# A second attention with its feed-forward: side work dealt out anew over 16 steps, constants loaded one stage earlier

## The chip, the cores and the metric

One core of a Trainium2 chip runs the whole program. The metric is the device time of one execution in microseconds; the kernel before took 1070.32 us in the median of three runs (1059.16 to 1071.33). The engines are called PE (TensorE, matmuls), DVE (VectorE), ACT (ScalarE), POOL (GpSimd) and SP (SyncE, which here only starts DMA transfers). Each works through its own list of instructions strictly in order and waits on semaphores for the others.

## The reference

Two transformer layers over 8 sequences of 256 tokens with 128 features. The first has an attention with relative positions and a mixture of experts; the second, which the change is about, has a causal attention with 16 heads of 8 features and a feed-forward part with weights and activations rounded to four bits:

```python
Q, K, V = (heads of content @ Wq, @ Wk, @ Wv)
alpha = softmax(Q K^T / sqrt(8))              # over all keys
alpha = where(causal, alpha, 0)               # cut after the softmax
Y = alpha V

def fp4_quant_dequant(x):                     # blocks of 16
    scale = max(max(abs(xb)) / 6.0, 1e-12)
    return grid(abs(xb / scale)) * sign(xb) * scale

h = layernorm(x) * (1 + ca) + sa;  x = x + ga * attention(h)
h = layernorm(x) * (1 + cb) + sb
x = x + gb * fp4_linear(silu(fp4_linear(h, w_gate)) * fp4_linear(h, w_up), w_down)
```

## The kernel before

The program runs in stages: setup, first attention, routing, `experts`, and `attention_causal`, which holds the second layer whole. `experts` leaves its rows in DRAM; the second layer gathers them, adds them to X and goes on.

`attention_causal` treats a sequence (index q, 0 to 7) as a unit of 16 heads. A head is one step g; the list of every engine is written by a loop over the steps, and a job belongs to the step `NH*q + offset`. The offsets (TAKE, STATS, XN, PROJ, OUT, FSTATS, QIN, FFN_IN, GATED, QMID, FFN_MID, FIN and so on) are numbers in the code, and within a step the order of the code holds. So a step mixes jobs of several sequences: the projections of a later one, the heads of the present one, the feed-forward of an earlier one.

Every step has the same main work for one head i:

- `scores` (PE, L1389, runs S_LEAD = 13 steps ahead) multiplies queries and keys into one of three score banks; `row_max` (DVE, L1759, L_negmax) takes the row maxima.
- After 8 heads `max_parts` (POOL, L1569 to L1575) splits the maxima into three bf16 parts, `max_rows` (PE, L1403) turns them into bank B, ACT copies them to M (L1660) and spreads them into eight heads' rows of Q9 (`spread_rows`, L1667, two copies of 4 heads). The maximum is so subtracted inside the next matmul.
- `turned_scores` (PE, L1414) computes the scores with keys on the partitions into one of two T banks; `exponent` (ACT, L1674) makes L_pT of them, into a ring of 8; `mask` (POOL, L1561) makes the cut copy L_pT_masked.
- Every fourth step `mix` (PE, L1432 and L1436) multiplies four heads with V and with ones (for the sums) into the O bank.

Once per sequence come the jobs at the side: `gather` (POOL, L1524), `share_first` (ACT, L1616), `take_up` (DVE), scale and add (POOL, L1529 and L1531), the norm (DVE, POOL, then ACT's `normed`, L1624), the projections in five parts through bank A (`project`, PE, and ACT's copies), three casts to bf16 parts that SP sends to DRAM and reads back as the rows of Q9 and K9 (`place_parts`); after the last mix ACT copies the O bank to L_oT (L1680), PE turns it back (`turn_back`, L1448), DVE divides (`outputs`), POOL scales and adds, a second norm follows, DVE rounds hn (`rounding`, nine operations of 256 columns), then ffn_in, gate (L1465), tanh, `twice_silu`, up (L1471), `gated`, a rounding of ffn_mid (nine operations of 704 columns, ending at L1796), `ffn_mid` (PE, L1481, and ACT's copies mT, L1700), `ffn_down` (L1488), `finish` (DVE, L1829), `result` (POOL) and `store` (SP). Banks 6 and 7 serve projections, max_rows, turn_back and feed-forward in turn, each with waits on whoever used them last.

At the start of the stage SP loads three weights, the causal mask, ones_in and six tails of K9 and Q9; the first gather is issued by POOL at the same time.

Of the kernel before, what the change touches and what calls it, by code (L numbers as in the profile page):

```python
# [12 lines left out]
F32 = mybir.dt.float32  # L13
# [3 lines left out]
ALU = mybir.AluOpType  # L17
# [113 lines left out]
def program(nc, t, out):  # L131
    with ExitStack() as ctx:
# [32 lines left out]
        experts(nc, t, mem, banks, ew)  # L165
        attention_causal(nc, t, mem, banks, out)
# [905 lines left out]
def experts(nc, t, mem, banks, ew):  # L1072

    with ExitStack() as ctx:
# [25 lines left out]
        def _(sp):  # L1100
# [4 lines left out]
            for e in range(2):  # L1105
                tokens(e, e)
            with sp.Fori(1, E // 2) as i:
# [104 lines left out]
def attention_causal(nc, t, mem, banks, out):  # L1212

    with ExitStack() as ctx:  # L1214
# [3 lines left out]
        def sem(name):  # L1218
# [13 lines left out]
        var, rstd, shift = sb("L1_var", [P, TB]), sb("L1_rstd", [P, TB]), sb("L1_shift", [P, TB])  # L1232
# [5 lines left out]
        Q9 = sb("Q9", [M_ROW + 3 * MG, 3, NH, S], BF16)  # L1238
        K9 = sb("K9", [M_ROW + 3 * MG, 3, NH, S], BF16)
# [4 lines left out]
        pT = sb("L1_pT", [P, 8, 4, P])  # L1244
        pM = sb("L1_pT_masked", [P, 8, 2, P])
# [5 lines left out]
        fvar, frstd, fshift = sb("ffn_var", [P, TB]), sb("ffn_rstd", [P, TB]), sb("ffn_shift", [P, TB])  # L1251
        hqT = sb("hqT", [P, TB, P])
        gate, mid = sb("ffn_gate", [P, TB, FI]), sb("ffn_mid", [P, TB, FI])
        size, step = sb("ffn_size", [P, TB * FI]), sb("ffn_step_size", [P, TB * FI])
        amax, qinv = sb("ffn_amax", [P, TB * FI // QBLK]), sb("ffn_qinv", [P, TB * FI // QBLK])
# [4 lines left out]
        S_bank, T_bank, O_bank, B_bank = (banks[0], banks[1], banks[5]), banks[2:4], banks[4], banks[7]  # L1260
        NS = len(S_bank)
        A_bank, F_bank = banks[6], (banks[7], banks[6])
# [4 lines left out]
        w_in, tails_in = sem("L1_w_in"), sem("L1_tails_in")  # L1267
# [11 lines left out]
        mparts_ready, m_full, m_copied, m_ready = (  # L1279
            sem(n) for n in ("L1_mparts_ready", "L1_m_full", "L1_m_copied", "L1_m_ready"))  # L1280
        turned_done, exp_done, masked, mix_done = (
            sem(n) for n in ("L1_turned_scores_done", "L1_exp_done", "L1_masked", "L1_mix_done"))
# [16 lines left out]
        STEPS = range(-40, NH * B + 44)  # L1299
# [9 lines left out]
        X_of = lambda q: X[:, TB * q:TB * q + TB, :]  # L1309
        G_of = lambda kind, q: G[:, kind, q:q + 1, :].broadcast_to([P, TB, P])  # L1310

        TAKE, STATS, XN, PROJ = -31, -29, -27, -26
        GATHER = -39
        M_AT = 5
        OUT, FSTATS, FNORM, QIN, FFN_IN, GATED, QMID, FFN_MID, FIN = 17, 20, 21, (23, 27), 28, 32, (32, 36), 37, 39

        @block.sync
        def _(sp):
            def place_parts(q):
# [7 lines left out]
                if q >= 3:  # L1327
                    sp.wait_ge(turned_done, NH * (q - 2))
# [13 lines left out]
            for dst, src in ((Wq, "L1_Wq"), (Wk, "L1_Wk"), (Wv, "L1_Wv"), (causal, "causal"), (ones_in, "ones_in")):  # L1342
                sp.dma_start(dst[:], t[src]).then_inc(w_in, 16)
            for n in range(3):
                sp.dma_start(K9[9 * DH:, n, :, :].rearrange("p h s -> p (h s)"), t["pick_max"]).then_inc(tails_in, 16)
                sp.dma_start(Q9[9 * DH:M_ROW, n, :, :].rearrange("p h s -> p (h s)"), t["pick_max"][0:M_ROW - 9 * DH]).then_inc(tails_in, 16)
            for q in range(B + 3):
                if q < B:
                    place_parts(q)
                if q >= 3:  # L1350
                    store(q - 3)
# [573 lines left out]
```

## Time and profile before

| | us |
|---|---|
| median of three runs (lowest, highest) | 1070.32 (1059.16, 1071.33) |
| the profiled execution | 1062.08 |
| its span, first to last instruction | 1060.3 |
| busy in the span: PE, DVE, ACT, POOL | 783.3, 549.4, 436.6, 309.8 |
| begin of the second layer (SP's first load of it) | 658.08 |

The profiled execution's own time is 1.8 us over its span. Busy shares are averages over stages of different kinds; what the second layer's time is made of has to be read inside that stage, from 658 us to the end. The profile gives the granted clock of TensorE as a share of its full 2.4 GHz.

### The profile page before, as it was taken

Reading aid. Unit: us, or ns where it says so; the run is one execution under the profiler, and the core shown is the slowest. Engines: PE = TensorE matmul, PEld = TensorE weight load, DVE = VectorE, ACT = ScalarE, POOL = GpSimd, SP = SyncE. Lnnn points to the kernel's source line nnn. Section 1 sums busy time; section 2 is a strip of 40 time slices with the busy share of each in tenths; the row PEclk is TensorE's granted clock in tenths of the full one; section 3 lists DMA queues with packets and bytes.
Section 4 is the critical chain, followed back from the end, with each engine's and each line's share of the span. In section 5 each row is a group of like instructions: output and inputs, shape, how many; then the busy total and the mean of one; then the engine's idle time right before and its main releaser. Section 6 shows DMA issues by size and latency. Waiting matters only on the chain. (4 is left out here: it accounts for less than half of the span.)

```text
span 1060.3 us, 29528 instructions
## 1 busy us (share of the span) xinstructions
PE 783.3 (74%) x11835; PEld 578.8 (55%) x11835; DVE 549.4 (52%) x1307; ACT 436.6 (41%) x1129; POOL 309.8 (29%) x448
## 2 busy tenths in 40 slices
PE   2289989798988989895189996157668667677643
PEld 1168778577776878684167775024435435444432
DVE  1448565546464565676422333035565665666653
ACT  0155636454544545442033331136545445454410
POOL 0410102020201111107500001236765666545720
PEclk7589989899897989896589998558888787797875
DMA  8241101101010101001222331433112022020000
GB/s 256 59 168 13 17 9 16 12 14 12 13 13 10 18 7 16 10 9 55 92 79 64 101 109 54 73 103 80 42 47 75 15 62 71 5 65 7 6 6 5
DMA packets 111734, 49.95 MB, mean 47 GB/s; under 512 B 77335, under 2 KB 104730, under 8 KB 110874
## 3 DMA queue, kind: packets, MB, share of 16 engines
q1 hardware_dynamic: 101954, 36.00, 14.2%
q10 hardware_dynamic: 7600, 7.88, 2.2%
q0 software_dynamic: 2048, 4.20, 1.5%
q8 instruction: 96, 1.57, 0.6%
q14 instruction: 36, 0.29, 0.1%
HBM read 34.40 MB, written 13.66 MB: 45 GB/s over the span
## 5 line engine op out<-in xcount | busy, mean ns | idle before, releaser
L688 ACT ACTIVATE probs<-bank,negmax 128x256 f32<-128x256 f32 x256 | 118.6, 471 | 62.3 <-DVE negmax L764 53.6
L1759 DVE TENSOR_REDUCE L_negmax<-bank 128x2 f32<-128x512 f32 x128 | 87.9, 691 | 104.3 <-PE bank L1389 102.9
L764 DVE TENSOR_REDUCE negmax<-bank 128x2 f32<-128x512 f32 x128 | 87.5, 684 | 84.7 <-PE bank L497 84.3
L530 PE MATMUL bank<-VT,pT 128*32 128x64 f32 (+1 forms) x7168 | 122.5, 216 | 1.9 <-DVE om L772 1.6
L695 ACT ACTIVATE pT<-bank 128x512 f32<-128x512 f32 x128 | 76.5, 598 | 106.0 <-PE bank L507 105.9
L530 PEld LDWEIGHTS bank<-VT,pT 128*32 128x32 f32 x7168 | 104.8, 112 | 25.1 <-issue 23.7
L1561 POOL TENSOR_TENSOR L_pT_masked<-L_pT,causal 128x256 f32<-128x256 f32 x128 | 98.0, 777 | 26.4 <-ACT L_pT L1674 26.0
L491 PE MATMUL bank<-keys,Qc 64*128 64x256 f32 x512 | 79.2, 431 | 23.8 <-DMA Qr<-queries_dram 15.8
L497 PE MATMUL bank<-EK,Qr 128*128 128x128 f32 (+1 forms) x512 | 93.6, 330 | 0.0
L497 PEld LDWEIGHTS bank<-EK,Qr 128*128 128x128 f32 x512 | 77.4, 205 | 23.4 <-issue 23.4
L507 PE MATMUL bank<-ident,probs 128*128 128x128 f32 x512 | 84.0, 289 | 1.6 <-ACT pT L695 1.3
L1674 ACT ACTIVATE L_pT<-bank 128x512 f32<-128x512 f32 x128 | 73.8, 596 | 14.4 <-PE bank L1414 13.8
L1414 PE MATMUL bank<-Q,K 120*128 120x256 bf16 x256 | 55.6, 305 | 30.6 <-ACT L_pT L1674 29.4
L772 DVE TENSOR_TENSOR om<-bank,pick 128x192 f32<-128x192 f32 x128 | 45.3, 354 | 49.9 <-PE bank L530 46.1
L507 PEld LDWEIGHTS bank<-ident,probs 128*128 128x128 f32 x512 | 62.7, 148 | 7.7 <-ACT probs L688 2.0
L777 DVE TENSOR_REDUCE o<-om 128x16 f32<-128x192 f32 x128 | 64.4, 503 | 4.4
L491 PEld LDWEIGHTS bank<-keys,Qc 64*128 64x128 f32 x512 | 47.7, 200 | 33.4 <-issue 22.7
L1389 PE MATMUL bank<-K,Q 96*128 96x256 bf16 x256 | 57.3, 313 | 7.5 <-DMA K<-qk_parts_dram 7.5
L598 POOL TENSOR_TENSOR route_rstd<-route_var,half_neg 128x2 f32<-128x2 f32 x16 | 11.2, 697 | 170.6 <-DVEq L809 143.2
L1202 DVE TENSOR_TENSOR hT<-silu_gate,bank 128x320 f32<-128x320 f32 x64 | 30.6, 487 | 56.5 <-PE bank L1135 45.8
L1171 ACT ACTIVATE silu_gate<-bank 128x320 f32<-128x320 f32 x64 | 27.2, 437 | 61.5 <-PE bank L1132 55.3
L688 ACT ACTIVATION_READ_ACCUMULATOR probs<-bank,negmax 128x1 f32 x256 | 51.5, 201 | 0.0
(235 smaller groups left out, 1329.2 us busy)
## 6 DMA issues: line engine op xcount, KB each, us to landing
Q<-qk_parts_dram SPq DMA_DIRECT2D x16, 288.0 KB
K<-qk_parts_dram SPq DMA_DIRECT2D x48, 96.0 KB
Qr<-queries_dram SPq DMA_DIRECT2D x256, 4.0 KB
G<-mod_rows_dram SPq DMA_DIRECT2D x2, 2048.0 KB, 9.2
W_sb<-in_W12T SPq DMA_DIRECT2D x8, 512.0 KB, 4.4
qk_parts_dram<-qk_parts SPq DMA_DIRECT2D x8, 384.0 KB, 2.7
expert_in<-zeros ACTq DMA_DIRECT2D x8, 320.0 KB, 3.4
xe<-expert_in SPq DMA_DIRECT2D x8, 320.0 KB, 3.0
```

What stands on the lines that cost most here:

```text
L491: pe.matmul(S_bank[(u + s) % 4][:, jj * S:(jj + 1) * S], Qc[rows, j, :, :].rearrange("p q h -> p (q h)"), keys[rows, par, j // 4, :], star ...
L497: mm = pe.matmul(S_bank[(u + s) % 4][:, jj * S + lo:jj * S + hi], Qr[:, par, s, j, :, :].rearrange("p q h -> p (q h)"), EK[:, 240 - QB * j ...
L507: mm = pe.transpose(PT_bank[:, n * P:(n + 1) * P], probs[:, u % 4, jj, c * P:(c + 1) * P], ident[:])
L530: mm = pe.matmul(O_bank[u % 2][rows, jj * P + at:jj * P + at + (QT * DH if at else 64)], pT[:, u % 2, jj, c, rows], vals, start=(n == 0 an ...
L688: a = act.activation(probs[:, u % 4, jj, :], S_bank[u % 4][:, jj * S:(jj + 1) * S], ACT.Exp, bias=negmax[:, u % 4, jj:jj + 1], accum_out=s ...
L695: act.activation(pT[:, u % 2, :, :, :], PT_bank[:].rearrange("p (j c n) -> p j c n", j=2, c=2), ACT.Identity).then_inc(pT_ready, 1)
L764: dve.tensor_reduce(negmax[:, u % 4, :], S_bank[u % 4][:].rearrange("p (j n) -> p j n", j=2), AX.X, ALU.max, negate=True).then_inc(max_don ...
L777: dve.tensor_reduce(o8[:, par, s, j:j + 2, :], om[:, u % 2, :, :].rearrange("p j (g d) -> p j d g", d=DH), AX.X, ALU.add).then_inc(summed, 1)
L1389: mm = pe.matmul(S_bank[i % NS][:, c * S:(c + 1) * S], Q9[0:M_ROW, q % 3, h, c * P:(c + 1) * P], K9[0:M_ROW, q % 3, h, :], start=True, sto ...
L1561: pool.tensor_tensor(pM[:, i % 8, :, :], pT[:, i % 8, 0:4:3, :], causal[:], ALU.mult).then_inc(masked, 1)
L1674: act.activation(pT[:, i % 8, :, :].rearrange("p n d -> p (n d)"), T_bank[i % 2][:], ACT.Exp).then_inc(exp_done, 1)
L1759: dve.tensor_reduce(negmax[:, i // MG % 2, :, i % MG], S_bank[i % NS][:].rearrange("p (c n) -> p c n", c=TB), AX.X, ALU.max, negate=True). ...
```

## The change

Everything that the side work of a sequence does stays; its steps, its banks and some of its pieces change.

- The buffers of the weights, mask, ones_in, Q9 and K9 are made before `experts` (`causal_buffers`), and their 11 loads are issued by SP in `experts` behind the first two token loads.
- S_LEAD goes from 13 to 15, MIX_LAG from 5 to 4; the score banks go from three to two; banks 5 and 7 serve turn_back and the first half of the feed-forward, bank 6 the projections, mid and down; in the last sequence the score banks serve the feed-forward.
- `max_rows` no longer uses bank B: it takes its place in the sequence of the two T banks (`next_t_bank`, `units_through`, `rows_through`), so that exponents and M copies free the T banks in one count, t_read.
- The ring of L_pT grows from 8 to 12; one `mask` instruction handles two heads; `mix` is cut into four parts, one per step, the sums first.
- The side jobs get new steps. A job that needs another engine's result mostly stands one or two steps behind it; ACT's copies come after the exponent of the step that follows the matmul. The sequences 5, 6 and 7 have tables of their own (DRAIN5, DRAIN6).
- `ffn_mid` goes through bank A in two halves. Each rounding has work buffers of its own. The norm's negated mean is made by DVE, not by POOL. The scale and the add of a residual are two steps; so are the two modulations.

```diff
+            for k, w in causal_in["W"].items():
+                sp.dma_start(w[:], t[f"L1_{k}"]).then_inc(causal_in["w_in"], 16)
...
-        S_bank, T_bank, O_bank, B_bank = (banks[0], banks[1], banks[5]), banks[2:4], banks[4], banks[7]
+        S_bank, T_bank, O_bank, A_bank = banks[0:2], banks[2:4], banks[4], banks[6]
...
-        S_LEAD, T_LEAD, EXP_LEAD, MIX_LAG = 13, 2, 1, 5
+        S_LEAD, T_LEAD, EXP_LEAD, MIX_LAG = 15, 2, 1, 4
...
+        def units_through(i):
+            return i + 1 + min((i + 2) // MG + 1, 2 * B)
+
+        def rows_through(m):
+            return max(MG * m + M_STEP + T_LEAD + 1, 0) + m + 1
...
+        STEADY = dict(out=20, back=22, att=23, scale=25, stats=28, norm=30, hn=32, modulate=33, qin=(38, 41), ffn_in=42, gate=44,
+                      silu=45, up=46, gated=47, qmid=(48, 54), mid=56, down=61, fin=62)
...
+            def next_t_bank(n):
+
+                if n > 2:
+                    pe.wait_ge(t_read, n - 2)
+                return T_bank[(n - 1) % 2]
...
-                if m >= 3 and m % 2:
-                    pe.wait_ge(read_out, (m - 3) // 2 + 1)
-                elif m >= 6:
-                    pe.wait_ge(fy_ready, m // 2 - 2)
-                elif m:
-                    pe.wait_ge(m_copied, m)
+                bank = next_t_bank(rows_through(m))
...
-                pool.tensor_tensor(pM[:, i % 8, :, :], pT[:, i % 8, 0:4:3, :], causal[:], ALU.mult).then_inc(masked, 1)
+                at = i % RING
+                pool.tensor_tensor(pM[:, at:at + 2, :, :], pT[:, at:at + 2, 0:4:3, :],
+                                   causal[:].unsqueeze(1).broadcast_to([P, 2, 2, P]), ALU.mult).then_inc(masked, 1)
```

Where the steps move instructions, three places show it. First PE's list in a full turn, at the feed-forward's middle (ffn_mid, mT) of one sequence, where L_xn belongs to a later one. Before:

```order
L1432 MATMUL bank<-L_pT_masked,L_V 32x128 x4
L1432 MATMUL bank<-L_pT,L_V 32x128 x4
L1432 MATMUL bank<-L_pT_masked,L_V 32x128 x4
L1436 MATMUL bank<-L_pT,ones_in 32x256 x8
L1481 MATMUL bank<-ident,ffn_mid 128x128 x2
L1481 MATMUL bank<-ident,ffn_mid 96x128
L1481 MATMUL bank<-ident,ffn_mid 128x128 x2
L1481 MATMUL bank<-ident,ffn_mid 96x128
L1414 MATMUL bank<-Q,K 128x256 x2
L1389 MATMUL bank<-K,Q 128x256 x2
L1363 MATMUL bank<-ident,L_xn 128x128 x2
L1488 MATMUL bank<-WdT,mT 128x128 x6
```

The same place in the list of the change:

```order
L1475 MATMUL bank<-L_pT_masked,L_V 32x128 x8
L1447 MATMUL bank<-Q,K 128x256 x2
L1422 MATMUL bank<-K,Q 128x256 x2
L1462 MATMUL bank<-L_pT,ones_in 32x256 x4
L1520 MATMUL bank<-ident,ffn_mid 128x128 x2
L1520 MATMUL bank<-ident,ffn_mid 96x128
L1447 MATMUL bank<-Q,K 128x256 x2
L1422 MATMUL bank<-K,Q 128x256 x2
L1462 MATMUL bank<-L_pT,ones_in 32x256 x4
L1520 MATMUL bank<-ident,ffn_mid 128x128 x2
L1520 MATMUL bank<-ident,ffn_mid 96x128
L1447 MATMUL bank<-Q,K 128x256 x2
```

A whole mix and both halves of ffn_mid stood in one step; now a part of a mix and half an ffn_mid stand in each, and down and the projection of L_xn have moved to other steps. Second, ACT's list behind a copy of L_oT in a full turn (L_max_rows is M, qk_parts are the casts, Q the spread rows). Before:

```order
L1680 ACTIVATE L_oT<-bank 128x512
L1674 ACTIVATE L_pT<-bank 128x512 x2
L1660 ACTIVATE L_max_rows<-bank 24x256
L1667 ACTIVATE Q<-L_max_rows 24x1024
L1674 ACTIVATE L_pT<-bank 128x512
L1667 ACTIVATE Q<-L_max_rows 24x1024
L1674 ACTIVATE L_pT<-bank 128x512
L1624 ACTIVATE L_xn<-X,L_shift,L_rstd 128x128 x2
L1624 ACTIVATE hn<-X,ffn_shift,ffn_rstd 128x128 x2
L1700 ACTIVATE mT<-bank 128x256
L1701 ACTIVATE mT<-bank 96x128
```

Behind the same copy in the change:

```order
L1731 ACTIVATE L_oT<-bank 128x512
L1724 ACTIVATE L_pT<-bank 128x512
L1709 ACTIVATE L_max_rows<-bank 24x256
L1724 ACTIVATE L_pT<-bank 128x512
L1676 ACTIVATE qk_parts<-bank 128x2x256
L1716 ACTIVATE Q<-L_max_rows 24x1024
L1724 ACTIVATE L_pT<-bank 128x512
L1701 ACTIVATE L_V<-bank 128x4x4x8 x2
L1724 ACTIVATE L_pT<-bank 128x512
L1716 ACTIVATE Q<-L_max_rows 24x1024
L1724 ACTIVATE L_pT<-bank 128x512 x2
L1750 ACTIVATE mT<-bank 128x256
```

Two norms and the mT copies stood between two exponents; now one or two copies stand there. Third, PE's list near its end, where the last heads are mixed (the gate, WgT, and the up, WuT, are those of sequence 6, L_oT that of sequence 7). Before:

```order
L1465 MATMUL bank<-WgT,hqT 128x352 x2
L1471 MATMUL bank<-WuT,hqT 128x352 x2
L1432 MATMUL bank<-L_pT_masked,L_V 32x128 x4
L1432 MATMUL bank<-L_pT,L_V 32x128 x4
L1432 MATMUL bank<-L_pT_masked,L_V 32x128 x4
L1436 MATMUL bank<-L_pT,ones_in 32x256 x8
L1448 MATMUL bank<-ident,L_oT 128x128 x4
L1481 MATMUL bank<-ident,ffn_mid 128x128 x2
```

The same place in the change:

```order
L1475 MATMUL bank<-L_pT,L_V 32x128 x4
L1496 MATMUL bank<-ident,hn 128x128 x2
L1520 MATMUL bank<-ident,ffn_mid 128x128 x2
L1520 MATMUL bank<-ident,ffn_mid 96x128
L1475 MATMUL bank<-L_pT_masked,L_V 32x128 x8
L1502 MATMUL bank<-WgT,hqT 128x352 x2
L1527 MATMUL bank<-WdT,mT 128x128 x6
L1487 MATMUL bank<-ident,L_oT 128x128 x4
L1508 MATMUL bank<-WuT,hqT 128x352 x2
```

Gate and up of sequence 6 stood ahead of the last mix; now the gate of sequence 6 and the down of sequence 5 stand between the last mix and the turning back of its outputs, and the up stands behind that.

## Rows read from the trace of the kernel before

**Rows 1.** Timeline: three copies of L_oT (start us, us, engine, line)
```profile
745.66 0.57 ACT L1680 ACTIVATE L_oT<-bank 128x512 f32<-128x512 f32 x1
...
777.90 0.60 ACT L1680 ACTIVATE L_oT<-bank 128x512 f32<-128x512 f32 x1 [1.17 <-PE bank L1436]
...
947.87 0.60 ACT L1680 ACTIVATE L_oT<-bank 128x512 f32<-128x512 f32 x1 [1.75 <-PE bank L1436]
...
1017.05 0.60 ACT L1680 ACTIVATE L_oT<-bank 128x512 f32<-128x512 f32 x1 [5.33 <-PE bank L1436]
```

**Rows 2.** Busy time of each engine in two stretches: four full turns, and the end
```profile
core 0: us, PE busy (x) PEld busy (x) DVE busy (x) ACT busy (x) POOL busy (x), PEclk, DMA share, GB/s
778.00:948.00 170.00, 119.45 (x1091) 76.15 (x1089) 105.17 (x217) 83.96 (x167) 102.88 (x160) 0.81 0.16 46
1017.00:1060.00 43.00, 15.71 (x50) 10.54 (x50) 19.99 (x41) 4.52 (x14) 6.34 (x9) 0.56 0.02 6
```

**Rows 3.** Waits in the four full turns, 778 to 948 us (total us, times, longest)
```profile
DVE L_negmax L1759 <- PE bank L1389: 55.8, 26, 5.7
...
PE bank L1403 <- POOL L_max_parts L1575: 17.6, 8, 3.5
...
PE bank L1414 <- ACT L_pT L1674: 13.8, 12, 1.7
...
PE bank L1363 <- ACT mT L1701: 8.3, 4, 2.3
PE bank L1481 <- DVE ffn_mid L1796: 7.1, 4, 1.8
```

**Rows 4.** Groups in the same four turns (count, busy us, mean ns, idle before)
```profile
L1796 DVE TENSOR_TENSOR hn<-ffn_size,ffn_amax 128x256 f32<-128x256 f32 x4 | 3.8, 954 | 0.0
...
L1561 POOL TENSOR_TENSOR L_pT_masked<-L_pT,causal 128x256 f32<-128x256 f32 x64 | 50.2, 793 | 11.5 <-ACT L_pT L1674 11.3
...
L1674 ACT ACTIVATE L_pT<-bank 128x512 f32<-128x512 f32 x64 | 37.2, 597 | 5.7 <-PE bank L1414 5.5
```

**Rows 5.** The same columns as rows 2, while the first gather is under way
```profile
666.00:668.00 2.00, 0.00 (x0) 0.00 (x0) 0.00 (x0) 0.00 (x0) 0.00 (x0) 0.50 1.14 164
```

**Rows 6.** Timeline of the stage's start
```profile
662.70 0.95 POOL L1524 DMA_INDIRECT Y<-expert_out,slot  x1 [0.30 <-issue]
675.40 0.69 ACT L1616 ACTIVATE y<-Y,share 128x128 f32<-128x128 f32 x2 [12.86 <-DMA Y<-expert_out,slot]
...
685.06 0.94 POOL L1524 DMA_INDIRECT Y<-expert_out,slot  x1 [0.30 <-issue]
...
690.04 0.69 ACT L1616 ACTIVATE y<-Y,share 128x128 f32<-128x128 f32 x2
...
697.20 1.99 PE L1389 MATMUL bank<-K,Q 96*128 96x256 bf16 x8 [7.53 <-DMA K<-qk_parts_dram]
...
708.92 0.19 POOL L1569 CAST L_max_parts<-L_negmax 128x16 bf16<-128x16 f32 x1 [6.70 <-DVE L_negmax L1759]
...
714.16 1.08 ACT L1674 ACTIVATE L_pT<-bank 128x512 f32<-128x512 f32 x2
```

**Rows 7.** Timeline of the stage's end, from the last row maximum
```profile
988.15 0.69 DVE L1759 TENSOR_REDUCE L_negmax<-bank 128x2 f32<-128x512 f32 x1
...
1030.89 0.42 DVE L1829 TENSOR_TENSOR ffn_y<-bank,G 128x256 f32<-128x256 f32 x1 [1.67 <-PE bank L1488]
...
1034.01 0.42 DVE L1796 TENSOR_TENSOR hn<-ffn_size,ffn_amax 128x256 f32<-128x256 f32 x1
...
1035.65 2.71 PE L1465 MATMUL bank<-WgT,hqT 128*128 128x352 f32 x4 [0.47 <-ACT hqT L1686]
...
1044.11 0.89 DVE L1785 TENSOR_REDUCE ffn_amax<-ffn_mid 128x44 f32<-128x704 f32 x1
...
1049.61 0.89 DVE L1796 TENSOR_TENSOR ffn_mid<-ffn_size,ffn_amax 128x704 f32<-128x704 f32 x1
...
1053.17 2.93 PE L1488 MATMUL bank<-WdT,mT 128*128 128x128 f32 x12 [1.07 <-ACT mT L1701]
```

More of the change, by code:

```diff
@@ L1069, in _, with experts @@
                     do()
-def experts(nc, t, mem, banks, ew):
+def experts(nc, t, mem, banks, ew, causal_in):
     with ExitStack() as ctx:
@@ L1307, in on, with after @@
             return due(g, at) is not None
[L1309 to L1315, printed above, removed]
+        def after(g, stage, late=0):
+            return [q for q in range(B) if g == NH * q + POST[q][stage] + late]
         @block.sync
@@ L1498, in _ @@
                     scores(g + S_LEAD)
[L1499 to L1517 removed]
+                k, part = divmod(g - MIX_LAG, 4)
+                if 0 <= k < NU // 4:
+                    mix(k, part)
+                if (g - M_STEP) % MG == 0 and 0 <= (g - M_STEP) // MG < 2 * B:
+                    max_rows((g - M_STEP) // MG)
+                for k in range(5):
+                    if on(g, PROJ[k]):
+                        project(due(g, PROJ[k]), k)
+                for q in after(g, "back"):
+                    turn_back(q)
+                for q in after(g, "ffn_in"):
+                    ffn_in(q)
+                for q in after(g, "gate"):
+                    ffn_gate(q)
+                for q in after(g, "up"):
+                    ffn_up(q)
+                for c in range(TB):
+                    for q in after(g, "mid", c):
+                        ffn_mid(q, c)
+                for q in after(g, "down"):
+                    ffn_down(q)
         @block.gpsimd
@@ new lines, in _ @@
+                for q in after(g, "scale"):
+                    pool.wait_ge(read_out, q + 1)
+                    scale(q, att, GA1, added)
+                for q in after(g, "scale", 1):
+                    add_rows(q, att, added)
+                for q in after(g, "norm"):
+                    norm(q, fvar_ready, fvar, frstd, fshift, hn_ready, frstd_ready, fshift_ready)
+                for n in range(2):
+                    for q in after(g, "modulate", n):
+                        modulate(q, n)
@@ L1608, in _ @@
+                for q in after(g, "fin", 2):
+                    result(q)
         @block.scalar
@@ L1801, in spaced @@
                 steps = between[1] - between[0] + 1
-                return [(NH * q + between[0] + n * steps // len(todo), do) for n, do in enumerate(todo)]
+                return [(NH * q + between[0] + n * steps // len(todo), q, do) for n, do in enumerate(todo)]
             def modulated(q):
@@ L1847, in _ @@
                     moments(X_of(q), stats, mv, var, shift_ready, var_ready, q)
[L1848 to L1851 removed]
+                for q in after(g, "att"):
+                    outputs(q)
+                for q in after(g, "stats"):
                     dve.wait_ge(added, 2 * q + 2)
@@ L1854, in _ @@
                 while quant and quant[0][0] <= g:
-                    quant.pop(0)[1]()
-                if on(g, FIN):
-                    finish(due(g, FIN))
+                    quant.pop(0)[2]()
+                for q in after(g, "fin"):
+                    finish(q)
 def kernel(**inputs):
```

390 lines of the change are left out of this document (195 added, 195 removed).

## The prediction

> **What bounds the kernel now.** I read the page first, for the span and for where each engine is busy; then the stretches of the second attention, the chain of output copies, the waits and the groups inside it, and last its two ends by timeline.
>
> The second attention runs from 658 us to the end at 1060.3 us, 402 us. Its beat is a turn of 16 steps (one sequence, 16 heads), and each turn ends with one copy of the outputs, L_oT. These copies come 32.2 us apart while no feed-forward work is running (745.66 to 777.90) and (947.87 - 777.90) / 4 = 42.5 us apart once it is [rows 1]. In four such turns no engine is full: per turn PE is busy 119.45 / 4 = 29.9 us, DVE 26.3, POOL 25.7, ACT 21.0, at a granted clock of 0.81 [rows 2]. So the turn is set by waits between engines that each run their list strictly in order. What PE stood still for [rows 3], per turn: 4.4 us for the split of the row maxima from POOL, 3.45 us for an exponent that frees a bank, 2.1 us for mT copies that hold bank A, 1.8 us for the rounding of ffn_mid. These are 11.7 of the 12.6 us that PE was not busy. DVE's own 14.0 us (55.8 / 4) is waiting for PE's scores: PE stands, and DVE behind it.
>
> **Change, part 1: the four waits of PE.** (a) Scores now lead by 15 steps and not 13, while max_rows stays at the fifth step before its group, so the last row maximum is two steps older when POOL splits it. Two steps of 2.1 us cover the longest single wait, 3.5 us; I take all 4.4 us, and nothing as the other bound, if POOL comes late with its other work. (b) ffn_mid stands two steps behind the last rounding operation, where it stood one, and bank A passes from mid and down to the projections with two steps between: the rows of PE's list in the section on the change show it. 1.8 + 2.1 = 3.9 us, all of it; half if DVE's rounding runs late. (c) ACT now does its copies after the exponent of a step and one step after the matmul that feeds them, so the exponent is rarely behind a copy that waits (ACT's rows there: between two exponents stands one copy, where up to three jobs stood). I take half of 3.45 us, 1.7; bounds nothing and 3.45. (d) Added: max_rows now takes its turn in the two T banks. Right after it, in one of the two places of a turn, PE's next turned score waits until ACT has copied L_oT (0.60) and done an exponent (0.60), with PE's M rows beside it: I estimate 1.3 us per turn, from nothing (DVE is late anyway) to 2.4 (both places).
>
> One turn: 42.5 - 4.4 - 3.9 - 1.7 + 1.3 = 33.8 us, 2.11 us per step. This is above every engine's busy time of [rows 2], PE's 29.9 being the nearest.
>
> Costed at nothing: two masks become one instruction. Its duration lies between one mask, 0.79 us, and two, 1.59 [rows 4]; I take 1.4, and POOL has 8 us of slack per turn. The additional product on DVE (-mean) and the removed ones on POOL are 0.2 us each, inside the same slack. Three score banks become two: PE may run one step less ahead of DVE, which is a rival below. Mix is cut into four parts of unchanged matmuls.
>
> **Part 2: the start.** Weights, masks and the K9/Q9 tails (11 transfers, six of them large) move from the start of this stage into the experts. Now they fill the DMA engines (share 1.14 at 666 us) [rows 5], and the first gather, last issued at 662.70, lands only at 675.40; the second, issued at 685.06 on empty engines, was there when ACT came for it at 690.04 [rows 6]. So it lands within 5.0 us, and the first would at 667.7: -7.7 us. Behind it, POOL's list now has one gather ahead of adding y1 to X and two ahead of the norm; two of them are not covered by DVE's statistics: 2 x 1.25 (0.95, and 0.30 to issue) = +2.5. From the first scores (697.20) to the split of the first maxima (708.92) it takes 11.7 us, because the second sequence's projections fall between; now their chain starts as the K9 rows land: an estimate of 9, -2.8. Sum -8.0: first exponent at 706.2 for 714.16. In the experts SP issues these transfers while it has only to wait for the first result, and their cover is the whole first expert; I take nothing, and 5 us if a token load is held.
>
> **Part 3: the steps.** Up to L_oT(0) the 18 steps from 714.16 to 745.66 took 1.75 us each; the new list has light steps up to 22: 24 x 1.75 = 42.0. Fifteen more without feed-forward, a little under the 32.2 / 16 = 2.0 of [rows 1], 1.95: 29.3. Then 74 full steps up to the last row maximum, 74 x 2.11 = 156.3. So it ends at 706.2 + 42.0 + 29.3 + 156.3 = 933.8, where it ended at 988.15 + 0.69 = 988.84 [rows 7].
>
> **Part 4: the end gets longer.** From there it took 1060.3 - 988.84 = 71.5 us. Now more is left: feed-forward of sequences 5, 6 and 7, where it was 6 and 7 and a rest of 5. (a) Before the last mix DVE has two roundings of 704 columns (one took 1044.11 to 1050.50, 6.4 us [rows 7]) and two of 256 (4.0 each, an estimate): 20.8 us; with some 4 for outputs, statistics and gate products and two waits of 3 for gate and up of sequence 5 it is about 31, where it was 28.2 up to L_oT(7) [rows 1]: +2.8. (b) turn_back(7) stands behind gate(6) and down(5), 2.71 and 2.93 us in the tail [rows 7], as PE's last rows in the section on the change show, with 0.8 of it beside the copy of L_oT: +4.8. (c) Ahead of the last statistics stand gated(6) and five of the nine roundings of 704 columns, some 4 us, after an up(6) that starts late; POOL's two products before them cover half: +2.0. (d) finish(6) waits for a down that starts later, where it waited 1.67: +2.2. (e) ffn_mid goes through bank A in halves, one more handover: +0.7. Sum +12.5, so 84 us (76 if the clock stays high or (b) overlaps, 92 if not).
>
> **Sum.** 933.8 + 84 = 1017.8 us of span, and 1.8 lie around it (1062.08 - 1060.3): 1019.6, say 1020. The profiled run lies 8 us under the median of the three runs, 1070.32 (1059.16 to 1071.33); 1020 is 4% under the one and 4.7% under the other. A change of 2% is about what a measurement of this kernel can tell from none.
>
> **Rivals.** *The clock rises with the density* (chance 0.15). The 29.9 us hold at 0.81; a denser PE could be granted more, and a turn of 31 us is 74 / 16 x 2.8 = 13 us less: 1007. Against it: the tail shows 0.56 [rows 2], and more of the work moves there.
>
> *Two score banks lock PE and DVE step by step* (0.18). On DVE three jobs now fall into steps 5 to 7 of a turn: the end of one rounding, the attention outputs, the begin of the next. If PE can't run ahead there, three sixteenths of DVE's 26.3 us, 4.9, stand beside PE's 29.9 and the 3.9 of waits that part 1 leaves (33.8 - 29.9): 38.7 us per turn, 74 / 16 x 4.9 = +23: 1043. For it: DVE's 14.0 us of waiting for scores even with three banks.
>
> *POOL's longer masks hold DVE* (0.10). An operation of DVE with two SBUF operands beside a mask took 954 ns in the full turns and 0.42 us alone [rows 4, 7]: 0.53 us lost against a mask of 0.79. Against a pair of 1.4 it would lose 1.1; with ten such operations per turn, 5.7 us more, +26: 1046. It decides only if most of the ten meet a mask. The Trainium skill, SBUF — State Buffer, section "Who interferes with whom", has this as an exclusive lock between VectorE with two SBUF inputs and a GpSimd instruction that reads SBUF, whoever starts first holding it to its end; by that, fewer and longer masks are no better for DVE, and the 954 ns agree with it.
>
> *The other side: ACT becomes the loop that everything waits in* (0.09). If the ten or so copies per turn stay just ahead of the next exponent and each finds its matmul unfinished, each costs the 1.15 us that PE now waits on average for an exponent (13.8 / 12) [rows 3]: +11.5 per turn, 45 us, +53: 1073. It turns the sign at 9 us per turn. Against it: every copy is a step later than its matmul. *The new order doesn't hold back waits at all and only the start gains* would give 1062 - 8 + 12 = 1066; little speaks for that.
>
> **How the numbers follow.** Forecast (turn of 32 to 36 us, 1005 to 1035): 0.48; the rivals as above. The range 992 to 1052 takes in the clock, those at 1043 and 1046 and the tail's bounds, and leaves out the last one and a start or tail at its worst. Faster by over 2% needs less than 1049 beside the median: forecast, clock and over half of those at 1043 and 1046, 0.78; within 2%: 0.15; slower: 0.07.
>
> **What would show it.** L_oT 33 to 35 us apart in the full turns; PE's wait for POOL's split gone and 1 to 2 us per turn on L_pT left; first exponent near 706; 80 us or more from the last row maximum to the end. Wrong if the copies of L_oT stay 40 us apart, with DVE full or with ACT waiting for PE.

## The result, and the profile after

The changed kernel takes 1013.87 us in the median of four runs (1006.39 to 1019.01), the kernel before, beside it, 1068.31: a ratio of 0.950, 95% interval 0.941 to 0.959. The forecast was 1020, the range 992 to 1052. The profiled execution took 1016.14 us, its span is 1014.3.

The copies of L_oT, as in [rows 1], show what became of the beat (timeline of the changed kernel; sequences 0, 1, 2, 4, 5 and 7):

```profile
738.61 0.58 ACT L1731 ACTIVATE L_oT<-bank 128x512 f32<-128x512 f32 x1
766.47 0.60 ACT L1731 ACTIVATE L_oT<-bank 128x512 f32<-128x512 f32 x1
797.07 0.58 ACT L1731 ACTIVATE L_oT<-bank 128x512 f32<-128x512 f32 x1
...
863.82 0.60 ACT L1731 ACTIVATE L_oT<-bank 128x512 f32<-128x512 f32 x1 [0.45 <-PE bank L1475]
...
896.39 0.60 ACT L1731 ACTIVATE L_oT<-bank 128x512 f32<-128x512 f32 x1 [1.84 <-PE bank L1475]
...
965.62 0.60 ACT L1731 ACTIVATE L_oT<-bank 128x512 f32<-128x512 f32 x1 [0.50 <-PE bank L1475]
```

The four turns from the second copy to the sixth take (896.39 - 766.47) / 4 = 32.5 us each, where they took 42.5. But they don't hold the same work: in the kernel before, each of the four has a whole sequence's side work, while in the changed one the first has no ffn_mid and ffn_down yet (these now stand later behind their attention) and the last has no projection to queries and keys any more. The two in between hold everything and take (863.82 - 797.07) / 2 = 33.4 us. The busy times in the four turns, in these two full ones, and in the first part of the tail (columns as in [rows 2]):

```profile
766.50:896.40 129.90, 109.40 (x1063) 59.63 (x1063) 103.72 (x210) 79.59 (x156) 83.54 (x111) 0.89 0.20 57
...
797.10:863.80 66.70, 56.35 (x544) 31.10 (x544) 56.05 (x113) 41.33 (x83) 44.47 (x58) 0.90 0.19 57
...
927.40:965.60 38.20, 23.86 (x255) 12.76 (x251) 27.55 (x51) 14.28 (x31) 17.76 (x20) 0.79 0.02 4
```

In a full turn PE is busy 28.2 us, not 29.9, at a mean granted clock of 0.90, not 0.81; DVE is now busy for as long, 28.0 us. The mean of the four turns is 27.35 us for PE, at 0.89; the rest of the difference is the work that two of them don't hold. The waits in the same four turns, which answer to [rows 3]:

```profile
DVE L_negmax L1812 <- PE bank L1422: 23.8, 25, 2.0
...
PE bank L1496 <- DVE hn L1849: 7.8, 4, 2.9
...
PE bank L1422 <- DVE L_negmax L1812: 7.6, 7, 2.2
...
PE bank L1447 <- ACT L_pT L1724: 4.5, 4, 1.1
```

PE's 17.6 us for the split of the maxima are gone, as are its waits for mT and ffn_mid; the exponents cost 4.5 where they cost 13.8. Two waits are new: 7.8 us at ffn_in (L1496) for DVE's rounding of hn, and 7.6 us at the scores (L1422) for a row maximum that frees one of the two score banks. DVE waits 24 us for scores, not 56.

The start, as in [rows 6]; the stage's first instruction on POOL is now at 656.80, and was at 658.09:

```profile
661.39 0.94 POOL L1565 DMA_INDIRECT Y<-expert_out,slot  x1 [0.30 <-issue]
663.94 0.69 ACT L1664 ACTIVATE y<-Y,share 128x128 f32<-128x128 f32 x2 [6.41 <-DMA Y<-expert_out,slot]
...
679.06 0.37 SPq L1363 DMA_DIRECT2D qk_parts_dram<-qk_parts  x1
...
690.63 0.59 PE L1422 MATMUL bank<-K,Q 96*128 96x256 bf16 x2 [3.91 <-DMA K<-qk_parts_dram]
...
700.04 0.20 POOL L1614 CAST L_max_parts<-L_negmax 128x16 bf16<-128x16 f32 x1
...
706.73 0.60 ACT L1724 ACTIVATE L_pT<-bank 128x512 f32<-128x512 f32 x1
```

And the tail, as in [rows 7]: the last row maximum, ffn_in(5), mid(5), turn_back(7), the last statistics, down(7):

```profile
926.71 0.69 DVE L1812 TENSOR_REDUCE L_negmax<-bank 128x2 f32<-128x512 f32 x1
...
941.66 0.69 PE L1496 MATMUL bank<-ident,hn 128*128 128x128 f32 x2 [7.40 <-DVE hn L1849]
...
961.63 0.90 PE L1520 MATMUL bank<-ident,ffn_mid 128*128 128x128 f32 x3 [5.25 <-DVE ffn_mid L1849]
...
968.80 0.60 PE L1487 MATMUL bank<-ident,L_oT 128*128 128x128 f32 x4
...
975.19 0.49 DVE L1794 BATCH_NORM_STATS2 ffn_stats<-X 128x6 f32<-128x128 f32 x2
...
1007.20 2.93 PE L1527 MATMUL bank<-WdT,mT 128*128 128x128 f32 x12 [0.63 <-ACT mT L1751]
```

From the last row maximum (ends 927.40) to the end it is 86.9 us, 38.2 of them up to L_oT(7); before it was 71.5 and 28.2.

### The profile page after: what moved, and what is told of

It is laid out like the page before. It is cut to its first block and busy times, and to the rows that moved or that the text cites. A ratio compares the mean times of both kernels' runs of the same rounds, so it can differ in the third digit from the quotient of the medians.

```text
span 1014.3 us, 29433 instructions
## 1 busy us (share of the span) xinstructions
PE 782.6 (77%) x11835; PEld 558.8 (55%) x11835; DVE 560.2 (55%) x1323; ACT 437.4 (43%) x1129; POOL 288.9 (28%) x367
## 3 DMA queue, kind: packets, MB, share of 16 engines
q1 hardware_dynamic: 101954, 36.00, 15.1%
## 5 line engine op out<-in xcount | busy, mean ns | idle before, releaser
L547 PEld LDWEIGHTS bank<-VT,pT 128*32 128x32 f32 x7168 | 105.2, 113 | 24.9 <-issue 23.6
L1605 POOL TENSOR_TENSOR L_pT_masked<-L_pT,causal 128x512 f32<-128x512 f32 x64 | 84.5, 1323 | 57.1 <-ACT L_pT L1724 57.0
L524 PE MATMUL bank<-ident,probs 128*128 128x128 f32 x512 | 82.6, 286 | 1.4 <-ACT pT L712 1.2
L1422 PE MATMUL bank<-K,Q 96*128 96x256 bf16 x256 | 57.5, 313 | 16.0 <-DVE L_negmax L1812 11.7
L1447 PE MATMUL bank<-Q,K 120*128 120x256 bf16 x256 | 54.8, 299 | 15.1 <-ACT L_pT L1724 14.4
```

The lines of the kernel that those rows point to most:

```text
L524: mm = pe.transpose(PT_bank[:, n * P:(n + 1) * P], probs[:, u % 4, jj, c * P:(c + 1) * P], ident[:])
L547: mm = pe.matmul(O_bank[u % 2][rows, jj * P + at:jj * P + at + (QT * DH if at else 64)], pT[:, u % 2, jj, c, rows], vals, start=(n == 0 an ...
L1422: mm = pe.matmul(S_bank[i % NS][:, c * S:(c + 1) * S], Q9[0:M_ROW, q % 3, h, c * P:(c + 1) * P], K9[0:M_ROW, q % 3, h, :], start=True, sto ...
L1605: pool.tensor_tensor(pM[:, at:at + 2, :, :], pT[:, at:at + 2, 0:4:3, :], causal[:].unsqueeze(1).broadcast_to([P, 2, 2, P]), ALU.mult).then ...
```

## The experiments

Every kernel was timed beside the kernel before; a ratio is to that one. "Turn" is (sixth copy of L_oT - second copy) / 4, "full turn" (fifth - third) / 2, the two turns that hold a whole sequence's side work in every kernel. The column "start" is from the stage's first POOL instruction to the first exponent, "tail" from the end of the last row maximum to the span's end.

| kernel | us | ratio (95%) | turn | full turn | start | tail |
|---|---|---|---|---|---|---|
| before | 1068.31 | | 42.5 | 42.5 | 56.1 | 71.5 |
| changed | 1013.87 | 0.950 (0.941-0.959) | 32.5 | 33.4 | 49.9 | 86.9 |
| e1 loads back at the stage | 1024.53 | 0.963 (0.959-0.968) | 31.9 | 33.1 | 62.8 | 86.5 |
| e2 lead 13 | 1014.59 | 0.953 (0.950-0.955) | 32.2 | 33.2 | 48.9 | 86.3 |
| e3 before, lead 15 | 1036.25 | 0.971 (0.968-0.975) | 37.4 | 37.7 | 58.1 | 72.7 |
| e4 single masks | 1013.46 | 0.953 (0.951-0.956) | 32.5 | 33.3 | 50.0 | 85.5 |
| e5 copies first | 1018.56 | 0.958 (0.956-0.961) | 33.4 | 34.7 | 50.3 | 87.0 |
| e6 copies in the same step | 1029.22 | 0.967 (0.964-0.970) | 34.1 | 34.6 | 48.8 | 87.1 |
| e7 before, two score banks | 1064.79 | 1.000 (0.997-1.002) | 42.7 | 42.7 | 57.1 | 70.2 |
| e8 gathers held back | 1024.06 | 0.962 (0.956-0.968) | 32.5 | 33.4 | 58.1 | 86.9 |
| e9 other tail | 1002.33 | 0.941 (0.935-0.947) | 32.4 | 33.3 | 49.8 | 75.1 |
| e10 packed side work | 1048.92 | 0.985 (0.980-0.990) | 40.1 | 40.4 | 48.9 | 82.6 |
| e11 second other tail | 1001.08 | 0.941 (0.937-0.945) | 32.3 | 33.3 | 50.0 | 73.7 |
| e12 e11 and hn earlier | 992.64 | 0.933 (0.930-0.936) | 31.4 | 32.1 | 50.2 | 72.7 |

**e1, the start alone.** The 11 loads go back to the head of the second attention's SP list:

```diff
             for e in range(2):
                 tokens(e, e)
-            for k, w in causal_in["W"].items(): ...      # all 11 loads
...
+            for k, w in causal_in["W"].items(): ...      # ahead of place_parts(0)
             for q in range(B + 5):
```

> The new kernel with one part undone: the 11 loads of weights, masks and K9/Q9 tails stand again at the head of the second attention's SP list. Theory (they fill the DMA engines while the first gathers want them): the copy that waits for the first gathers comes about 17 us after the stage's first instruction where it came 7.1, the first exponent about 10 us later (near 717), the turns stay 32 to 33 us, and the kernel takes 1022 to 1026. Rival (the gathers' wait was hidden by other work of the start): the first exponent moves by less than 3 us and the time by less than that.

```profile
674.30 0.69 ACT L1664 ACTIVATE y<-Y,share 128x128 f32<-128x128 f32 x2 [15.37 <-DMA Y<-expert_out,slot]
...
717.22 0.60 ACT L1724 ACTIVATE L_pT<-bank 128x512 f32<-128x512 f32 x1
```

The copy that needs the first gather comes 19.8 us after the stage's begin (654.47), not 7.1; the first exponent 12.9 us later, counted from there; the full turns are the same within 0.3 us, and the kernel takes 10.7 us more. The loads did hold the gathers, and moving them is worth some 11 us.

**e2 and e3, the lead alone, from both sides.** One number each:

```diff
-        S_LEAD, T_LEAD, EXP_LEAD, MIX_LAG = 15, 2, 1, 4
+        S_LEAD, T_LEAD, EXP_LEAD, MIX_LAG = 13, 2, 1, 4
```

> The new kernel with the scores 13 steps ahead again where they are 15; all else stays. Theory (the prediction's largest term: the split of the row maxima came too late by up to 3.5 us twice a turn): PE waits about 13 to 17 us in four full turns for the split again, a turn takes 32.5 + 4.4 = 36.9 us, and the time goes up by some 25 us, to about 1040. Rival (PE had slack by now that takes such a wait in, or the stand still only replaces DVE's lateness): a turn of under 34 us and less than 8 us in all.

```diff
-        S_LEAD, T_LEAD, EXP_LEAD, MIX_LAG = 13, 2, 1, 5
+        S_LEAD, T_LEAD, EXP_LEAD, MIX_LAG = 15, 2, 1, 5
```

> The kernel before with one number changed: scores 15 steps ahead, not 13. Theory (each term of the turn can be had alone): PE's wait for the split goes, a turn falls by 4.4 us from 42.5 to 38.1, and the time by about 25 us, to 1043. Rival (the waits of the turn are one chain; what is taken from one is waited at the next, since the two ends of a step still wait for each other): a turn of over 40.5 us, and a time within 12 us of the one before.

In the kernel before, the lead takes 5.1 us off a turn and 2.9% off the whole. In the changed one its removal costs nothing: 32.2 and 32.5 us, where 36.9 was expected. The waits of e2 (four turns from 765.5):

```profile
POOL L_max_parts L1614 <- DVE L_negmax L1812: 24.5, 8, 3.7
...
PE bank L1496 <- DVE hn L1849: 5.3, 4, 1.4
...
PE bank L1437 <- POOL L_max_parts L1620: 4.2, 4, 1.6
```

PE's wait for the split is back with 1.05 us per turn, not 4.4; the one at ffn_in falls by 0.6, that for exponents from 1.1 to 0.2, the one at the score banks grows by 0.5. The sum of PE's waits stays at 5.0 us per turn: the small wait takes the place of others. POOL waits 24.5 us in front of the split for DVE's last maximum, as it did in the kernel before (35.2 us in its four turns), so in both it is the maximum that is late and not POOL. And of e3 (four turns from 778.5), with its busy times:

```profile
DVE L_negmax L1759 <- PE bank L1389: 40.8, 24, 4.2
...
PE bank L1403 <- DVE L_att L1769: 13.9, 4, 3.8
PE bank L1414 <- ACT L_pT L1674: 12.4, 13, 1.7
```

```profile
778.50:927.90 149.40, 109.94 (x1089) 68.31 (x1088) 105.19 (x217) 83.27 (x166) 102.15 (x161) 0.87 0.19 52
```

The split is no longer waited for, but max_rows (L1403) now waits 3.5 us per turn for DVE's outputs, which hold bank B; the T banks of the change have no such wait. That the turn fell by 5.1 all the same has two halves: PE stands still for 9.9 us of a turn, not 12.6, and is busy for 27.5, not 29.9, with the same matmuls at a clock of 0.87.

**e7, two score banks alone**, in the kernel before:

```diff
-        S_bank, T_bank, O_bank, B_bank = (banks[0], banks[1], banks[5]), banks[2:4], banks[4], banks[7]
+        S_bank, T_bank, O_bank, B_bank = (banks[0], banks[1]), banks[2:4], banks[4], banks[7]
```

> The kernel before with two score banks in place of three; the third is left unused. Theory (the prediction's rival of 0.18, two banks lock PE and DVE step by step): PE waits for row maxima 5 us a turn and more, a full turn goes from 42.5 to 47 us, 1100 in all. Forecast's view (one step less of lead is taken in by the idle time of both): less than 1 us a turn, 1066 to 1074.

Nothing: 42.7 for 42.5 us. The third bank was idle stock, and the rival with 0.18 has no price there. PE's longest wait stays the split:

```profile
PE bank L1403 <- POOL L_max_parts L1575: 16.8, 8, 3.3
```

**e10, the side work packed again.** The banks, the lead, the mix and the late copies of the change, but the side work behind an attention packed into steps 20 to 43, with three bank waits fitted to that:

```diff
+        STEADY = dict(out=20, back=21, att=21, scale=22, stats=23, norm=24, hn=24, modulate=25, qin=(26, 30), ffn_in=31, gate=32,
+                      silu=33, up=34, gated=35, qmid=(35, 39), mid=40, down=42, fin=43)
+        POST = [STEADY] * B
```

> The new kernel with its banks, its lead, its four-part mix and ACT's copies one step late, but with the side work behind a sequence's attention packed as the kernel before had it: outputs, statistics, roundings, feed-forward one right behind the other in steps 20 to 43, not spread over 20 to 62 (three waits of PE for banks fitted to that). Theory (spreading is what brings the turn from 37.4, which the lead alone gave, to 32.5): a turn of 36 to 38 us, 1035 or more less what a shorter end gives back, some 10: 1025 to 1040. Rival (it is the banks: max_rows in the T banks, bank A free of the gate products): a turn of 32 to 33.5 us, and with the shorter end some 1005.

A turn takes 40.1 us, more than the 36 to 38 expected. Four of them (774.2 to 934.5):

```profile
PE bank L1517 <- DVE ffn_mid L1846: 16.9, 4, 4.8
...
PE bank L1419 <- DVE L_negmax L1809: 11.1, 10, 1.7
...
PE bank L1493 <- DVE hn L1846: 10.0, 4, 3.7
...
PE bank L1444 <- ACT L_pT L1721: 4.5, 4, 1.1
```

```profile
774.20:934.50 160.30, 117.07 (x1081) 64.65 (x1081) 117.04 (x217) 80.96 (x159) 88.49 (x112) 0.84 0.16 47
```

PE's four waits are 42.5 / 4 = 10.6 us per turn, for 19.9 / 4 = 5.0 in the changed kernel. In the two full turns it is 40.4 us for 33.4, with PE busy for 29.3 us, not 28.2, and standing for 11.1, not 5.2. So of the 9.1 us that a full turn fell, 7.0 are lost again with this packing, when banks, lead and late copies stay. That is the price of this packing and not a clean price of the dealing: e3 has the dealing of the kernel before and of the change the lead alone, and its full turn of 37.7 us is 2.7 shorter than that of e10. Of the shorter end that was expected, some 10 us, 4 came (82.6 for 86.9).

**e5 and e6, ACT's copies.** In e5 the copies stand ahead of the exponent of the same step, in e6 behind it but a step earlier:

```diff
-                if 0 <= g + EXP_LEAD < NU:
-                    exponent(g + EXP_LEAD)
                 for k in range(5):
                     if on(g, PROJ[k] + 1):
                         project(due(g, PROJ[k] + 1), k)
...
+                if 0 <= g + EXP_LEAD < NU:
+                    exponent(g + EXP_LEAD)
```

> The new kernel with ACT's copies for the projections, hqT and mT put ahead of the exponent of their step; they stay one step behind their matmul. Theory (the prediction's term c, the exponent waits behind a copy that waits): PE's wait for exponents goes from 1.1 to some 3 us a turn, a turn to 34.2 us, 8 us more in all, near 1022. Rival (one step of distance is enough, whichever comes first): less than 0.5 us a turn. Other rival (the loop in which everything waits for ACT, the prediction's 0.09): 5 us a turn and more, above 1035.

```diff
-                    if on(g, PROJ[k] + 1):
-                        project(due(g, PROJ[k] + 1), k)
+                    if on(g, PROJ[k]):
+                        project(due(g, PROJ[k]), k)
...
```

> The new kernel with these copies behind the exponent, but in the step of their matmul and not one later, as the kernel before had them. ACT then waits at each of the nine copies of a turn for a matmul that PE issues at the end of that step. Theory: the distance of one step is what counts, not the order inside a step: PE waits 3.5 us and more a turn for exponents, a turn takes 35 to 37 us, 1030 to 1038. Rival (the order inside the step is all; the exponent is in front in both): less than 0.7 us a turn. The prediction's loop in ACT at its full price, 1.15 us for each of the copies, would be 10 us a turn and 1080.

The order inside the step is worth 0.9 us per turn (the expected 1.7 was twice too much), the step of distance 1.6; in the two full turns 1.3 and 1.2, so which counts for more per turn isn't settled. e6 also loses 4.3 us up to L_oT(0) (36.2 us from the first exponent for 31.9). The reason is not the one expected: PE's wait for exponents stays at 4.5 us in four turns in e5 and 4.4 in e6, as in the changed kernel. In e5 the loss is in PE's waits for spread rows (2.4 us), the rounding of hn and the score banks (0.8 and 1.3 more). In e6 (four turns from 773.9) ACT waits at each cast and V copy for its matmul, and PE then for ACT:

```profile
PE bank L1447 <- ACT Q L1716: 6.5, 4, 1.6
...
ACT qk_parts L1676 <- PE bank L1405: 6.4, 4, 1.6
ACT L_V L1701 <- PE bank L1410: 5.7, 4, 1.4
```

**e4, masks one by one** at the same place of POOL's list:

```diff
-                pool.tensor_tensor(pM[:, at:at + 2, :, :], pT[:, at:at + 2, 0:4:3, :],
-                                   causal[:].unsqueeze(1).broadcast_to([P, 2, 2, P]), ALU.mult).then_inc(masked, 1)
+                pool.tensor_tensor(pM[:, at, :, :], pT[:, at, 0:4:3, :], causal[:], ALU.mult)
+                pool.tensor_tensor(pM[:, at + 1, :, :], pT[:, at + 1, 0:4:3, :], causal[:], ALU.mult).then_inc(masked, 1)
```

> The new kernel with each mask instruction of 128x512 cut into two of 128x256 at the same place in POOL's list. Theory (the prediction's 'nothing': POOL has slack, and DVE idles some 6 us a turn, which takes in what a mask holds back): POOL 2 to 3 us busier per turn, a turn of 32 to 33 us, the time within 4 us of the new kernel's. Rival (long masks hold DVE's operations on SBUF, 0.7 us each for the 256-column ones that took 1.0 us for 0.29): with masks half as long DVE is 2 us less busy a turn and a turn falls to 31 us, 1004 in all.

Groups in four turns, of the changed kernel first, then of e4:

```profile
L1845 DVE TENSOR_SCALAR hn_step_size<-hn_size 128x256 int32<-128x256 int32 x4 | 4.0, 1008 | 0.1
```

```profile
L1845 DVE TENSOR_SCALAR hn_step_size<-hn_size 128x256 int32<-128x256 int32 x4 | 2.8, 703 | 0.1
```

```profile
L1605 POOL TENSOR_TENSOR L_pT_masked<-L_pT,causal 128x256 f32<-128x256 f32 x32 | 25.1, 786 | 26.0 <-ACT L_pT L1724 26.0
L1606 POOL TENSOR_TENSOR L_pT_masked<-L_pT,causal 128x256 f32<-128x256 f32 x32 | 24.4, 763 | 0.0
```

A pair costs 786 + 763 ns as two and 1313 as one. The operation that stood out on DVE gets shorter (it takes 0.29 us alone in the tail), but others get longer, the last of ffn_mid's rounding from 1152 to 1381 ns; DVE's sum stays (103.2 for 103.7 us) and so does the turn. The Trainium skill (SBUF — State Buffer, "Who interferes with whom") counts tensor_scalar, in its two-port modes, among the operations that share an exclusive lock with GpSimd; the stretched 1008 ns agree with that, and this run shows that the length of one mask is not what it costs DVE in sum.

**e8, the third sequence's gathers.** From the sending of the last part to the first scores it was 11.6 us, and 8.8 before.

```diff
+                if q == 2 and c == 0 and k == 0:
+                    for half in range(2):
+                        pool.wait_ge(qk_in[half], 64)
```

> The new kernel with one wait added on POOL: the third sequence's gathers start only when the first sequence's Q9/K9 rows have landed. Theory (these gathers run beside that transfer and make it 11.6 us from the sending of the last part to the first scores, where it was 8.8): back to about 9 us, the first exponent 2 to 3 us earlier, counted from the stage's first instruction (49.9 us after it now), and the time lower by as much at most. Rival (the transfer is longer for another reason): 11 us and more between the two, and no gain.

The busy share of the DMA engines in 40 slices of 0.5 us, from 679 us in the changed kernel and from 678 in e8:

```profile
DMA  0099750009277965989544655342100000007990
```

```profile
DMA  0009970000857562786454400000021004004000
```

The second block is the reading back of both halves. It ends 14.4 us after its sending (at 679.06) with the gathers beside it and 10.9 us (at 678.59) without; in the kernel before, where no gather fell there, 11.1. So the gathers do lengthen it by 3.5 us. The trace's semaphore events tell the two halves apart: the last transfer of the first half is counted 11.4 us after the sending in the changed kernel, 8.9 in e8 and 8.6 in the kernel before, that of the second half 15.1, 11.8 and 12.0. So the half that the first scores wait for is 2.5 us later beside the gathers. But the kernel got 10 us slower (6.5 between the two traced runs):

```profile
691.17 0.99 POOL L1568 DMA_INDIRECT Y<-expert_out,slot  x1 [11.87 <-DMA K<-qk_parts_dram]
...
696.35 0.88 ACT L1675 ACTIVATE L_xn<-X,L_shift,L_rstd 128x128 f32<-128x128 f32 x2 [16.02 <-POOL L_shift L1586]
...
697.27 0.69 PE L1396 MATMUL bank<-ident,L_xn 128*128 128x128 f32 x2 [17.43 <-ACT L_xn L1675]
```

POOL waits 11.9 us in front of the gathers, the second sequence's norm stands behind them in its list, PE's transposes of xn behind that, and the first scores behind these. What the wait saves on the transfer, its place in the list costs more than twice over (the start takes 58.1 us, not 49.9).

**e9 and e11, the tail.** e9 gives sequences 4 to 7 tables of their own: ffn_in(5) six steps later, turn_back(7) ahead of gate(6), mid(5) and down(5) behind it. e11 puts more of sequence 7 first.

```diff
+        DRAIN5 = dict(STEADY, qin=(39, 41), ffn_in=45, gate=47, silu=48, up=49, gated=50, qmid=(55, 60), mid=61, down=63, fin=66)
...
+        DRAIN7 = dict(STEADY, back=21, att=22, scale=23, stats=26, norm=27, hn=28, modulate=29, qin=(31, 33), ffn_in=34, gate=36, silu=39, up=41,
+                      gated=42, qmid=(42, 46), mid=47, down=50, fin=51)
```

> The new kernel with other steps for the side work of sequences 4 to 7 alone. ffn_in(5) and mid(4) stand later on PE, so that no exponent waits behind DVE's rounding; turn_back(7) stands ahead of gate(6) and of mid(5) and down(5), and hn(7) is rounded before mid(6). Theory: from the last row maximum to the last output copy it takes 22 to 28 us for 38.2, since PE waited 12.7 us in it for two roundings; and from there to the end about as long as now (48.7), as DVE's 41 us of work in the first 61 us of the tail have 19 us of gaps to move into: 996 to 1004 in all. Rival (DVE's list is the bound; what is taken from the first part is done in the second): the second part grows by what the first loses, and the time stays within 4 us of 1014.

```profile
941.62 0.69 PE L1499 MATMUL bank<-ident,hn 128*128 128x128 f32 x2 [2.12 <-DVE hn L1852]
...
951.24 0.60 ACT L1734 ACTIVATE L_oT<-bank 128x512 f32<-128x512 f32 x1 [3.35 <-PE bank L1478]
```

From the last row maximum (ends 925.83) to L_oT(7) it is 25.4 us for 38.2; the rest takes 49.7 for 48.7. PE's 12.7 us of standing there were on the path.

> The other tail (which gave 1002) once more, with sequence 7's chain put first on DVE and PE: outputs(7) before the rounding of hn(6), ffn_in(7) before down(5), silu(7) in the middle of the rounding of mid(6). Theory: 2.4, 2.6 and 3 us that the last chain stood behind these in the tail go: 49.7 us from the last output copy to the end become 42 to 45, and the time 995 to 998. Rival (the low clock and DVE's fullness set the second part): under 2 us, 1000 to 1003.

Only 1.4 us more, since the rival holds here: from L_oT(7) on DVE is busy 20.6 of 23.1 us,

```profile
950.90:974.00 23.10, 11.08 (x38) 6.38 (x38) 20.64 (x48) 4.97 (x13) 4.16 (x6) 0.70 0.00 1
```

and who goes first there matters little.

**e12, PE's new wait.** e11 with one more edit:

```diff
-hn=32, modulate=33, qin=(38, 41), ffn_in=42
+hn=32, modulate=33, qin=(37, 40), ffn_in=42
```

> The second of the two other tails (1001) with the rounding of hn one step earlier in the full turns, steps 37 to 40 in place of 38 to 41. Theory (PE's largest wait in the full turns is now for that rounding at ffn_in, 7.8 us in four turns): a step of 2 us takes 1.6 of the 1.95 us per turn, 6 to 8 us in all: a turn of 30.7 to 31.2 us, 993 to 996. Rival (PE only arrives earlier at the next wait, DVE's row maxima, since two score banks hold it there): under 0.5 us a turn, 999 to 1002.

992.64 us, faster than both kernels (against the changed one 2%). PE's wait at ffn_in is gone; part of it came back at the score banks (10.5 us, 7 times, in 764 to 890 us, for 7.6 in e11), so a turn fell by 0.9 us and not by 1.6:

```profile
PE bank L1425 <- DVE L_negmax L1815: 10.5, 7, 2.7
```

## Why the prediction came out as it did

The time lies 6 us under the forecast and inside the range, but several terms missed and partly cancelled. In the traced run the span is 1014.3 us for 1017.8: the first exponent came 0.5 us later than forecast (the stage itself began 1.3 us earlier than before), the steps up to L_oT(1) took 7.6 less, those up to the last row maximum 0.7 more, the tail 2.9 more. That so little is left is partly luck.

- **The turn, part 1.** 33.8 us predicted for a turn with all its work, 33.4 measured in the two that hold it, by another sum. It was 29.9 of PE's work plus 3.9 of waits; it is 28.2 plus 5.2. *The clock rises with the density*, a rival with 0.15, was a part of the truth: 1.7 us per turn. The term of 4.4 us for the lead is real in the kernel before (e3) but is not what the change lives on (e2): waits were added up as if each had one cure, and another part of the change had cured this one too; which part, no run separates. The step "one of the places behind max_rows costs 1.3" was right: PE's four waits for an exponent that are left, 1.1 us per turn, all stand right behind max_rows, at the copy of L_oT. So of the old wait for exponents half was credited and all of it went. The cause that the prediction gave, ACT's copies for the projections and the feed-forward, is not borne out: in the kernel before PE waited behind the copy of M and the spreading of its rows twice a turn, and behind the gate's tanh once, and undoing the late copies (e5, e6) doesn't bring this wait back. In the change an exponent stands between the copy of M and each spreading; whether that is the cure was not tried. First the kernel before, then the change:

```profile
783.89 1.05 ACT L1667 ACTIVATE Q<-L_max_rows 24x1024 bf16<-24x1024 bf16 x1
785.62 0.61 PE L1414 MATMUL bank<-Q,K 120*128 120x256 bf16 x2 [1.33 <-ACT L_pT L1674]
```

```profile
767.61 0.39 PE L1447 MATMUL bank<-Q,K 120*128 120x256 bf16 x2 [1.11 <-ACT L_pT L1724]
```

- **What was not seen:** ffn_in behind the rounding of hn, 1.95 us per turn. The place was not among those weighed; e12 shows that it was on the path, with 0.9 us of a turn.
- **The start, part 2.** -8.0 predicted, -6.2 measured, from five steps: the gather -10.2 for -7.7 (it landed within 2.6 us of its last issue; 5.0 was a bound read off a later one that nobody waited for), the way from there to the sending of the parts +2.1, for +2.5 put down to the gathers ahead on POOL, first scores to split -2.3 for -2.8; missing were +2.8 for the reading back beside the third gathers (e8) and +1.5 from the split to the first exponent.
- **The light steps, part 3,** failed: 1.75 us was read from the steps before, which held their own waits (PE busy 23.6 of 31.5 us there). Now 21 steps from the first exponent to L_oT(0) take 31.9 us, 1.52 each. Up to L_oT(1) that is 59.7 us for 42.0 + 13 x 1.95 = 67.4, and these 7.6 are why the last row maximum ends at 927.4 and not at 933.8; from L_oT(1) on, 160.9 us for 160.2, nothing came in: the four turns took 129.9 us for 135.2, the twelve steps behind them 31.0 for 25.3.
- **The tail, part 4.** 84 predicted, 86.9 measured; term (a) was mis-sized: 31 us up to L_oT(7), measured 38.2. It added up DVE's work but not that PE's list holds ffn_in(5) and mid(5) ahead of the last heads' matmuls, so that attention itself stood 7.4 and 5.25 us. The terms behind it came out smaller than put down: L_oT to turn_back 3.2 us where it was 0.65, (b) +2.5 for 4.8; turn_back to the last statistics 6.4 where it was 5.5, (c) +0.9 for 2.0; (d) 1.4 for 2.2. So the tail's sum is near for two misses of opposite sign. e9 shows (a) as a matter of order: 12.8 us of it go without any less work.
- **The rivals.** Two banks locking step by step: priced at 23 us, nothing in e7, and 1.9 us per turn of PE waiting in the changed kernel. Longer masks: nothing in e4. The loop in ACT: 1.6 us per turn even in e6, not 11.5. Nothing held back: only e1 shows what the start alone is worth, 11 us of 54.

What stays open: what banks, mix and POOL's lighter list bring by themselves was not taken apart. e10 has all of them and the lead, and its turn is still longer than with the lead alone in the kernel before (e3), so the parts don't add up; the dealing of the kernel before together with the rest of the change was not run.

## What to carry to other kernels

When waits of strictly ordered lists are added up, ask of each whether another part of the change cures it too; try a one-number edit on the kernel before and its undoing on the kernel after, since the two need not agree. Here a result should be made some steps before its reader comes: in the changed kernel, packing the side work as in e10 cost 7.0 us of a full turn, and taking back the lead nothing. In a tail, keep out of the list of the engine that still drives the main loop whatever waits for another engine, and before a wait is added to a list, read what stands behind it.

## What the hardware showed

The mean granted clock (the levels are 1.2 and 2.4 GHz) rose when PE stood still for less of a turn. The cleanest case is e3, one number in the same list: PE stood still for 9.9 us of a turn and not 12.6, the clock was 0.87 and not 0.81, and the same matmuls kept PE busy for 27.5 us and not 29.9 (clock times busy time is 24 us in both). So there a wait taken away paid twice. The two do not always go together: the full turns of the changed kernel are at 0.90 with 5.2 us of standing still, but the four turns of e5 and e6 are at 0.91 with 6.3 and 6.5, and PE is busy for 28.2 us in the former, more than in e3. The second surprise is that a transfer on one queue was lengthened by small gathers on another: the reading back of Q9 and K9 took 14.4 and 14.6 us (changed kernel, e1) with four of them beside it, and 11.1 and 10.9 (before, e8) without, though many slices of the longer one show the DMA engines about half idle.
